# Cross attention to 257 keys: another order of projections, transposes and picks, and a 257th key on 128 rows; linear attention scales its contexts before the next statistics

## The edit

It makes six edits. TensorE projects the next keys right behind the scores in every step, and puts the value projection between the two halves of the transposes. ScalarE copies the last key's share of the output at the start of a step, ahead of the value copy. VectorE makes three of the four picks before the maximum and one after the keys, where it was two and two. The last key's weights, values and batch pattern lie on 128 rows instead of 64 (half of `last_of` is zeroed once). The linear transformer's VectorE scales the contexts before it takes the next chunk's statistics.

```diff
+    c["own_batch"] = (row[:, None] // 32 == np.arange(BPT)[None])
+    c["own_head"] = (row[:, None] % 32 == ch[None] // 8)
-    LAST = BPT * G * J
+    LAST = BPT * 2 * G * J
+        last_of = sc.sb("last_of", [P, 2, BPT, 2, G, J])
...
+            pool.memset(last_of[:], 0.0).then_inc(s_blank, 1)
...
             def step(i, n):                                  # TensorE
                 if exists(i, n):
                     scores(i, n)
-                if n % 4 != 2:
-                    side(i, n)
                 if exists(i, n + 1):
                     project_keys(i, n + 1)
-                if n % 4 == 2:
-                    side(i, n)
+                side(i, n)
+                if exists(i, n - 2):
+                    turn(i, n - 2, 0)
                 if exists(i, n + 1):
                     project_values(i, n + 1)
                 if exists(i, n - 2):
-                    turn(i, n - 2, 0)
                     turn(i, n - 2, 1)
                 if exists(i, n - 3):
                     values(i, n - 3)
...
+            def begin(i, n):                                 # ScalarE
+                t = n // 4
                 if n % 4 == 2 and tile_exists(i, t - 1):
+                    if exists(i, n + 1):
+                        act.wait_ge(s_vp, i * N + n + 2)
                     act.wait_ge(s_alone, i * 2 + t)
                     if tile_exists(i, t - 3):
                         act.wait_ge(s_out, i * 2 + t - 2)
                     act.activation(aT[:, (t - 1) % 2], psum[:, V_BANK, SIDE], ACT.Copy).then_inc(s_begun, 1)
...
             def step(i, n):
+                begin(i, n - 1)
                 if exists(i, n):
                     values_out(i, n)
...
                 if picks:                                    # VectorE
-                    pick(i, n // 4 - 1, (0, 1))
+                    pick(i, n // 4 - 1, (0, 1, 2))
                 if exists(i, n):
                     maximum(i, n)
                 if exists(i, n + 1):
                     keys(i, n + 1)
                 if picks:
-                    pick(i, n // 4 - 1, (2, 3))
+                    pick(i, n // 4 - 1, (3,))
...
                     totals(now, q, q_stat, DH, s_q_exp, s_q_sum, s_q_inv, s_soft)   # linear transformer
+                if one.exists:
+                    own_context(one)
                 if following.exists:
                     statistics(0, following, s_stats1, s_moments1, s_norm1)
-                if one.exists:
-                    own_context(one)
...
-        np.repeat(context[:, :, SK - 1].reshape(P, TILES, BPT), 16, axis=2)
+        np.repeat(context[:, :, SK - 1].reshape(P, TILES, BPT), 32, axis=2)
```

## What the kernel has to compute

```python
# cross attention, three times, all float32 (h = normalised x)
q, k, v = h @ Wq + bq, ctx @ Wk + bk, ctx @ Wv + bv   # 32 queries, 257 keys per batch
p = softmax(scale * q_head @ k_head.T [+ mask])       # 16 heads of 8 channels
x = x + concat(p @ v_head) @ Wo + bo
# linear attention, one of six layers, 8 heads of 16 channels
q = softmax(q, axis=-1); k = softmax(k, axis=-2)
context = einsum('bhnd,bhne->bhde', k, v)
x = x + einsum('bhnd,bhde->bhne', q, context) @ wo + bo
x = x + leaky(layernorm(x) @ w1) @ w2
```

## Where the time went without the edit

| | |
|---|---|
| time, median of three | 4113.51 us |
| profiled execution: its own time, its span | 4109.33 us, 4107.5 us |
| busy in the span: TensorE matmul, weight load | 3492.1 us (85%), 2461.5 us (60%) |
| busy: VectorE, ScalarE, GpSimd | 2644.9, 2328.0, 2494.2 us |
| first cross attention, from one batch's scores to the next (starts 301.13, 304.81, 308.64, 312.49, 316.75 us) | 3.68, 3.83, 3.85, 4.26 us |
| exponentials of the three cross attentions, 512 each | 236.4, 236.4, 236.3 us busy; 144.3, 138.8, 137.1 us idle before them, for the maximum |
| linear transformer, from one step to the next (VectorE starts the scaling at 903.39 and 920.38 us) | 16.99 us |

### One profiled run, no edit

How to read it: one execution, slowest core, us unless ns; L and a number is a source line. 1 busy time by engine, 2 the same in 40 slices (tenths; PEclk the granted TensorE clock), 3 DMA queues, 4 the chain that set the end, 5 groups by cost and what they waited for, 6 DMA issues and landing times. The chain is left out here.

```text
span 4107.5 us, 119937 instructions
## 1 busy us (share of the span) xinstructions
PE 3492.1 (85%) x44674; PEld 2461.5 (60%) x44674; DVE 2644.9 (64%) x6958; ACT 2328.0 (57%) x6315; POOL 2494.2 (61%) x2841
## 2 busy tenths in 40 slices
PE   7999959999999759698498999988589999787866
PEld 5666637777677547455366666655367777453444
DVE  6777756666666433477334887766767777663655
ACT  6777735555555424287223777754557777553633
POOL 6666656777677553476423887655456666755733
PEclk9999979999999869999699999989689999887978
DMA  2111010000000112200122111110011111000023
GB/s 71 34 37 37 29 67 5 7 11 11 6 7 2 49 55 77 60 22 28 59 71 71 42 47 36 38 63 3 1 44 33 38 33 33 2 2 6 2 87 94
DMA packets 90550, 145.92 MB, mean 36 GB/s; under 512 B 10112, under 2 KB 66816, under 8 KB 89664
## 3 DMA queue, kind: packets, MB, share of 16 engines
q1 hardware_dynamic: 79936, 119.72, 9.1%
q0 software_dynamic: 10240, 20.99, 1.7%
HBM read 109.61 MB, written 31.06 MB: 34 GB/s over the span
## 5 line engine op out<-in xcount | busy, mean ns | idle before, releaser
L2228 POOL TENSOR_TENSOR t_cross_E<-t_cross_E,t_cross_inverse 128x1028 f32<-128x1028 f32 x128 | 243.3, 1901 | 144.7 <-DVE t_cross_inverse L2500 144.7
L2228 POOL TENSOR_TENSOR a_cross_E<-a_cross_E,a_cross_inverse 128x1028 f32<-128x1028 f32 x128 | 243.3, 1901 | 140.0 <-DVE a_cross_inverse L2500 140.0
L2448 ACT ACTIVATE t_cross_E<-t_cross_psum,t_cross_negtop 128x257 f32<-128x257 f32 x512 | 236.4, 475 | 144.3 <-DVE t_cross_negtop L2490 144.3
L2448 ACT ACTIVATE a_cross_E<-a_cross_psum,a_cross_negtop 128x257 f32<-128x257 f32 x512 | 236.4, 475 | 138.8 <-DVE a_cross_negtop L2490 138.8
L2448 ACT ACTIVATE e_cross_E<-e_cross_psum,e_cross_negtop 128x257 f32<-128x257 f32 x512 | 236.3, 474 | 137.1 <-DVE e_cross_negtop L2490 137.1
L2228 POOL TENSOR_TENSOR e_cross_E<-e_cross_E,e_cross_inverse 128x1028 f32<-128x1028 f32 x128 | 243.3, 1901 | 101.2 <-DVE e_cross_inverse L2500 101.2
L3058 PE MATMUL l_psum<-l_ffn_w,l_hidden 128*128 128x128 f32 x1536 | 214.1, 283 | 3.0 <-POOL l_hidden L2931 3.0
L3058 PEld LDWEIGHTS l_psum<-l_ffn_w,l_hidden 128*128 128x128 f32 x1536 | 191.4, 193 | 29.9 <-issue 22.2
L3051 PE MATMUL l_psum<-l_hT,l_ffn_w 128*128 128x512 f32 x384 | 204.1, 634 | 0.9 <-ACT l_hT L3115 0.9
L2490 DVE TENSOR_REDUCE t_cross_negtop<-t_cross_psum 128x2 f32<-128x514 f32 x256 | 165.1, 687 | 53.5 <-PE t_cross_psum L2312 53.5
L2490 DVE TENSOR_REDUCE a_cross_negtop<-a_cross_psum 128x2 f32<-128x514 f32 x256 | 165.1, 686 | 48.5 <-PE a_cross_psum L2307 48.3
(11 more groups left out here) (751 smaller groups left out, 11122.4 us busy)
## 6 DMA issues: line engine op xcount, KB each, us to landing
a_cross_context<-context SPq DMA_DIRECT2D x32, 546.0 KB, 3.5
e_cross_context<-context SPq DMA_DIRECT2D x32, 546.0 KB, 3.5
t_cross_context<-context SPq DMA_DIRECT2D x32, 546.0 KB, 3.5
u_moe_weights<-pack_u_moe SPq DMA_DIRECT2D x1, 5633.0 KB, 16.4
slots<-l_blank SPq DMA_DIRECT2D x6, 832.0 KB, 12.1
a_moe_x_slots<-slots SPq DMA_DIRECT2D x26, 192.0 KB, 2.8
slots<-a_moe_y_slots SPq DMA_DIRECT2D x26, 192.0 KB, 2.1
c_moe_x_slots<-slots SPq DMA_DIRECT2D x26, 192.0 KB, 2.8
```

The lines of the kernel that those rows point to most:

```text
L2228: pool.tensor_tensor(E[:, n % N], E[:, n % N], spread(inverse[:, n % 4], SK, 2), ALU.mult).then_inc(s_unit, 1)
L2448: act.activation(E[:, n % N, g], psum[:, g, 0:SK], ACT.Exp, bias=negtop[:, n % 2, g:g + 1], accum_out=total[:, n % 2, g:g + 1]).then_inc(s ...
```

## On the chip

Run time went down by 1.5%.

The changed kernel takes 4049.15 us (median of four runs, 4046.11 to 4054.11) against 4112.68 us for the kernel before in the same comparison (4108.28 to 4114.84). The ratio is 0.985, 95% interval 0.9834 to 0.9866: about 62 us faster. The forecast was 4099 us with a range of 4074 to 4121, so the direction was right and the size was not. One kernel further down had one execution of 4430.97 us, at a granted clock of 0.735 where its others had 0.92; it is left out of that kernel's numbers.

What follows compares the result with a forecast made beforehand. Attention was taken as paced by the scores, maximum and exponentials loop, the linear transformer by the chain from statistics over GpSimd to the down projection: 4113.5 - 40 + 26 = 4099.5, about 4099 us, range 4074 to 4121.

Steps and rivals of the forecast that it cites:

- a tile of four steps: Attention stages: a tile falls from 15.62 to about 15.20 us, about 40 us over 32 tiles in each of three stages.
- the order of the projections: Attention, second step: key projection stood behind a wait for the queries; moved ahead, it frees about 0.14 us.
- the 128 rows: Attention, third step: the last key's weight load overlaps the matmul before it, so the step falls from 3.85 to 3.7 us.
- the picks: Attention, fourth step of 4.26 us: the pick that held the value matmuls at the end goes, about 0.13 us.
- the copy and the third pick: Attention, fourth step: ScalarE's copy comes earlier, but the third pick adds 0.37 us, so the maximum hardly moves.
- the loop of scores, maximum and exponentials alone: Attention stages: scores, maximum, four exponentials and next scores form a closed loop; the shortest step, 3.68 us, is that alone.
- the chain from the statistics over GpSimd to the down projection: Linear transformer: 0 to 0.2 us of slack, so each of 48 steps grows 0.45 to 0.66 us, 22 to 32 us.
- this wait: Linear transformer: the change spares TensorE a wait of some 0.7 us; no gain was counted for it.
- The strongest way to the other side: 128-row load does not overlap, fourth step gains nothing: 14 us gain against 32 lost, about 4131 us; slower given 0.20.

Runs made afterwards that it cites:

- The measured pairs: Kernel before with a stretch in front timing GpSimd's normalisations beside one VectorE operation after another: up to 1911 ns beside the leaky operation, 783 ns otherwise alone.

## Review

### Why the prediction had the direction and not the size

**The attention stages: right in size.** The prediction said that a tile of four steps falls from 15.62 to about 15.20 us, some 40 us in all. Measured: 15.20 us, and with the attention edits alone the kernel took 4075.55 us, 38 us faster (ratio 0.9907).

**How that sum was split among the edits: wrong.** The prediction gave each edit its own share: the order of the projections 0.14 us in the step of batch 1, the 128 rows 0.16 us in batch 2, the picks 0.13 us in batch 3. With all edits together the three steps fell by just that (to 3.69, 3.69 and 4.14 us), but not for these reasons. The order alone changed nothing (ratio 1.001) and neither did the 128 rows alone (1.0007). The rows did shorten batch 2 from 3.85 to 3.68 us, but the picks of batch 3 wait for a copy on ScalarE that did not move, so its step grew from 4.26 to 4.42. Order and rows together gave 13 us. The early copy then takes batch 3 from 4.42 to 3.90 us, and the third pick ahead of the maximum puts it back to 4.14. The prediction let the copy and the third pick cancel each other, and expected its 0.13 us from the last pick no longer holding up the value matmuls; that 0.12 us came out is luck. Changed back to two picks on either side, the kernel took 4034.62 us, 19 us less than the changed one.

**The name of the loop: wrong.** The prediction took the shortest step, 3.68 us, for the loop of scores, maximum and exponentials alone. With the value matmuls moved behind the next scores and all picks behind the maximum, steps of 3.50 us appeared and the kernel took 3982.5 us. The 3.68 us were a second loop, from the maximum over the copy of the keys, the second transposes and the values to the next scores.

**The linear transformer: the step that failed.** The prediction said that the chain from the statistics over GpSimd to the down projection "closes on itself with 0 to 0.2 us of slack", so that 0.66 us put ahead of the statistics cost 22 to 32 us. With that order alone the kernel took 4091.75 us and was 21 us faster. This is nearly the whole error: 26 us of loss forecast, 21 us of gain measured, 47 us apart, and the time missed was 50. Nor was the slack that small. With the contexts first and the normalisations kept at their old 3.69 us by an extra leaky operation, the kernel took 4109.52 us (ratio 0.9991, 0.9982 to 1.0001): the moments came about 0.6 us later, and nothing was lost. The direction of the whole came from the attention stages. Two things were missed.

First, another chain set the step, and the change shortens it. TensorE waited 33.9 us, 0.72 us in each of 47 steps, for the scaled contexts; behind them come the attention product, its output projection and the next transposes. The prediction named this wait and put no price on it. With the contexts first it is 1.4 us. For GpSimd's hidden additions, the end of the chain that the prediction took for the limit, TensorE had waited 6.6 us in all. With the 0.66 us added ahead of the statistics but the contexts left where they were, the kernel took 27 us more, and it was this wait that grew, to 62.7 us; the wait for the hidden additions stayed at 5.8 us.

Second, the 3.69 us of GpSimd's four normalisations were not its own work. In nearly every step one of the four lay across VectorE's leaky operation and took 1.36 us in place of 0.79. The delay of 0.6 us carried it out of the way, so the chain over GpSimd, later by 0.6 us at its start, got back 0.57 us. This is what the main gain of the stage hangs on: with the extra leaky operation put in that place the 21 us were all but gone (4109.52 us), while a sum along rows of the same 0.69 us in the same place left the kernel at 4090.26 us. The Trainium skill gives a reason ("SBUF — State Buffer", SBUF: two separate sides): VectorE and GpSimd share a pair of ports as an exclusive lock, which a VectorE operation takes in a two-port mode or when it has two SBUF inputs, and whichever of the two engines comes second blocks for the whole instruction. The measured pairs agree: two SBUF inputs gave up to 1.91 us for a GpSimd operation of 0.78, one PSUM input gave 0.80. The Trainium skill alone would have flagged the leaky operation, which reads the same tile twice. The row to look at was that of the normalisations in the profile of before: a mean of 925 ns, between a minimum of 788 and a maximum of 1362.

After the change the chain over GpSimd is the one that TensorE waits for: 34 us of waits for the hidden additions, of loads and matmuls together, where there were 6.6. So the two chains lie close to each other, and of 33 us of removed waiting only 21 us arrived. How the difference divides was not worked out.

**The strongest way to the other side**, a load that does not overlap, did not happen: the 128-row load starts 0.22 us before its matmul.

### What to carry to other kernels

A chain that looks closed in a timeline may still have room, and need not be the one that sets the step; look for a wait that comes back in every step (here 47 waits of 0.72 us in 48 steps), since it can lie on the chain that does. Durations are not constants when operations are shifted against each other: if one line has a minimum of 788 ns and a maximum of 1362, find out what it overlaps before adding it up. And where several late arrivals follow each other in a pipeline, edits are not additive: each of two gave nothing and both 13 us, because a copy on another engine, which the next operations wait for, had not moved. Moving the copy took 0.52 us off that step, and a further edit put 0.24 us back, which the sum of all edits hid.

### What the hardware showed that was not expected

- GpSimd's 128x128 normalisation takes 0.78 us, and up to 1.91 us beside a VectorE operation that takes both its inputs from SBUF, here the same tile twice (128x512, 0.68 us each). Beside a row sum, a product with PSUM or statistics it takes 0.79 to 0.80 us. VectorE's own 128x128 normalisations slow down as well: five took 1.37 us alone and 2.31 us beside GpSimd's additions.
- A weight load of 64 rows began together with its matmul, and so did the 128-row load behind it; with 128 rows throughout, loads began 0.11 to 0.22 us ahead. In one step that was worth 0.17 us. Which property of the 64-row load holds it up was not tried.
